# Five engine programs with a loop over 64 blocks, and the same programs written out in line

**Profile.** The page is one execution under the profiler, slowest core; times in us unless marked ns, Lnnn a source line. Parts: engine busy times, 40 slices in busy tenths (PEclk is TensorE's granted clock), DMA queues, the critical chain, the costliest instruction groups (busy, mean ns, idle before and its releaser), DMA issues.

```text
span 2613.6 us, 32227 instructions
## 1 busy us (share of the span) xinstructions
PE 2446.3 (94%) x8112; PEld 1498.9 (57%) x8112; DVE 2256.6 (86%) x2478; ACT 1755.5 (67%) x2402; POOL 1970.6 (75%) x1206
## 2 busy tenths in 40 slices
PE   0599999999999999999999999999999999999999
PEld 0365565656556565655656565565656556566643
DVE  0499989989888998989899998989999898999961
ACT  1477777767767776777677676767767676776731
POOL 6678788787878878787887877788787778855630
PEclk9899999999999999999999999999999999999999
DMA  2644453444445344444544443444445344444400
GB/s 61 164 114 123 113 139 108 129 111 130 107 112 138 106 127 115 126 111 119 132 112 124 112 135 101 120 131 113 124 112 136 100 122 129 113 122 115 123 34 1
DMA packets 195438, 298.23 MB, mean 114 GB/s; under 512 B 41342, under 2 KB 55934, under 8 KB 195196
## 3 DMA queue, kind: packets, MB, share of 16 engines
q1 hardware_dynamic: 175364, 292.16, 40.2%
q0 software_dynamic: 19968, 5.15, 2.4%
q10 hardware_dynamic: 8, 0.01, 0.0%
HBM read 287.33 MB, written 9.84 MB: 114 GB/s over the span
## 4 chain that ended last, share of the span: by engine, by line
POOL 50%; issue 22%; DVE 12%; PE 7%; ACT 5%; SPq 2%; DMA 1%; DVEq 0%; POOLq 0%; ACTq 0%
POOL p_lo L433 33%; POOL emb L422 17%; DVE prod L702 7%; PE acc L828 4%; ACT p_hi L538 3%; DVE prod L682 2%; ACT hid L508 2%; DVE d_lo L713 2%; PE acc L883 1%; DVE stage L708 1%; SPq L355 1%; DMA x_copy<-x_scratch 1%; PE hid L874 1%; PE hid L872 1%; SPq L338 1%
## 5 line engine op out<-in xcount | busy, mean ns | idle before, releaser
L433 POOL TENSOR_TENSOR p_lo<-prod,p_hi 128x1024 fp32r<-128x1024 f32 x576 | 1372.7, 2389 | 392.4 <-ACT p_hi L538 386.6
L702 DVE TENSOR_TENSOR prod<-hid,x_copy 128x1024 f32<-128x1024 f32 x1024 | 1227.3, 1214 | 120.2 <-POOL p_lo L433 65.2
L828 PE MATMUL acc<-prod,w_sb 128*128 128x512 f32 (+1 forms) x2688 | 1230.8, 594 | 0.1
L538 ACT ACTIVATE p_hi<-prod 128x1024 fp32r<-128x1024 f32 x576 | 608.2, 1056 | 266.0 <-DVE prod L702 261.0
L828 PEld LDWEIGHTS acc<-prod,w_sb 128*128 128x128 f32 (+1 forms) x2688 | 505.5, 190 | 465.7 <-issue 428.0
L508 ACT ACTIVATE hid<-acc,b_sb 32x512 f32<-32x512 f32 x1024 | 659.7, 644 | 136.9 <-DVE prod L702 112.0
L422 POOL DMA_INDIRECT emb<-tbl_in,ids_tile x624 | 597.1, 957 | 155.0 <-issue 129.1
L828 PE MATMUL acc<-p_hi,w_hi 128*128 128x512 f32 x1152 | 554.7, 481 | 0.8 <-ACT p_hi L538 0.8
L546 ACT ACTIVATE d_hi<-stage 128x512 fp32r<-128x512 f32 x512 | 305.6, 597 | 292.5 <-DVE stage L708 284.6
L828 PE MATMUL acc<-p_hi,w_lo 128*128 128x512 f32 x1152 | 451.5, 392 | 0.0
L828 PE MATMUL acc<-p_lo,w_hi 128*128 128x512 f32 x1152 | 367.9, 400 | 69.2 <-POOL p_lo L433 67.9
(11 more groups left out here) (34 smaller groups left out, 705.0 us busy)
## 6 DMA issues: line engine op xcount, KB each, us to landing
x_copy<-x_scratch SPq DMA_DIRECT2D x1280, 128.0 KB, 3.0
x_shift<-x_scratch SPq DMA_DIRECT2D x448, 234.0 KB
emb<-tbl_in,ids_tile POOLq DMA_INDIRECT x624
x_scratch<-x_t SPq DMA_DIRECT2D x64, 78.0 KB
x_scratch<-x_t SPq DMA_DIRECT2D x64, 40.0 KB
z_scratch<-z SPq DMA_DIRECT2D x32, 64.0 KB
x_copy<-w_split_in SPq DMA_DIRECT2D x1, 1664.0 KB
x_copy<-z_scratch SPq DMA_DIRECT2D x2, 768.0 KB, 5.4
```

The source lines that it names most:

```text
L433: nc.gpsimd.tensor_tensor(p_lo[:, at, :, :], prod[:, pos, :, :], p_hi[:, at, :, :].bitcast(F32), ALU.subtract).then_inc(lo_ready, 1)
L538: nc.scalar.activation(p_hi[:, index % P_RING, :, :], prod[:, pos, :, :], ACT.Copy).then_inc(hi_ready, 1)
L702: nc.vector.tensor_tensor(prod[:, slot, :, :], left.unsqueeze(1).to_broadcast([P, PAIR, COLS]), x_copy[:, r % XC, pair * PAIR:(pair + 1) * ...
L828: return nc.tensor.matmul(bank, w, rhs, start=first, stop=last)
```

**Timings so far.**

| what | value |
|---|---|
| time, median of 3 runs | 2617.18 us (2615.34 to 2617.51) |
| span of the profiled execution, first to last instruction | 2613.6 us |
| instructions in the trace | 32227 |
| TensorE matmul busy | 2446.3 us, 94% |
| VectorE busy | 2256.6 us, 86% |
| GpSimd busy | 1970.6 us, 75% |
| ScalarE busy | 1755.5 us, 67% |
| DMA queue of instructions: packets, moved | 85, 0.70 MB |
| mean granted TensorE clock | 0.996 |

**Reference program.**

```python
e = jnp.stack([tbl_f[ids[:, f]] for f in range(39)], axis=1)       # (2048, 39, 16)
h = e
for i, S in enumerate([128, 128, 128]):
    out = relu(einsum('bfd,bgd,fgs->bsd', e, h, W[i].reshape(39, h.shape[1], S)) + b[i][None, :, None])
    h, direct = (out[:, :64], out[:, 64:]) if i != 2 else (h, out)
    outs.append(direct)
z = sum(concatenate(outs, axis=1), axis=-1)                        # over the width
h = concatenate([z, dense_ctx], axis=1)
y = relu(relu(h @ W_top1 + b_top1) @ W_top2 + b_top2) @ W_top3     # (2048, 1)
```

**Patch.** The loops of SyncE, GpSimd, ScalarE, VectorE and TensorE are replaced by plain Python loops over all 64 blocks, so that every block is written out in each engine's program, and block numbers, wait values and addresses are constants everywhere. The order of work within each engine is the same. A helper that nothing called is removed.

```diff
@@ sync
-            for r in range(BPT):
-                step(r, r, 0)
-            with sp.Fori(1, TILES - 2) as t:
-                for j in range(BPT):
-                    step(t * BPT + j, 2 * BPT + j, t)
-            for r in range(BLOCKS - 2 * BPT, BLOCKS):
+            for r in range(BLOCKS):
                 step(r, r, r // BPT)
@@ gpsimd
-            for r in range(BPT):
-                step(r, r, 0)
-            with pool.Fori(1, TILES - 2) as t:
-                for j in range(BPT):
-                    step(t * BPT + j, 2 * BPT + j, t)
-            for r in range(BLOCKS - 2 * BPT, BLOCKS):
+            for r in range(BLOCKS):
                 step(r, r, r // BPT)
@@ scalar (vector and tensor alike, with dve.Fori and pe.Fori)
-            for r in range(BPT):
-                step(r, r, 0)
-            with act.Fori(1, TILES - 1) as t:
-                for j in range(BPT):
-                    step(t * BPT + j, 2 * BPT + j, t)
-            for r in range(BLOCKS - BPT, BLOCKS):
-                step(r, r, TILES - 1)
+            for r in range(BLOCKS):
+                step(r, r, r // BPT)
```

More of the change, by code:

```diff
@@ L282, in wait_contracted @@
                 eng.wait_ge(split_used if kind == "P" else whole_used, before)
-        def steps(eng, body):
-            for r in range(BPT):
-                body(r, r)
-            with eng.Fori(1, TILES - 1) as t:
-                for j in range(BPT):
-                    body(t * BPT + j, 2 * BPT + j)
-            for r in range(BLOCKS - BPT, BLOCKS):
-                body(r, r)
         @block.sync
```

**Forecast.** TensorE was taken to set the pace in the blocks, with VectorE's jump stalls reaching it as waits. Removing them was priced at 37 us, between 26 and 49: 2617 - 37 = 2580 us, range 2558 to 2600 us.

**After the run.** Change in run time: -0.48%.

The kernel written out takes 2603.03 us (median of 4 runs, 2602.81 to 2604.28), the one before 2616.26 us (4 runs, 2614.83 to 2617.51): a ratio of 0.9952, with a 95% interval of 0.9939 to 0.9964. It is faster by 13.2 us, where 37 us were forecast. The profiled span went from 2613.6 to 2601.3 us, and the trace from 32227 to 27067 instructions.

The account below looks back on a forecast made before the run.

Parts of the forecast that it names:

- TensorE sets the pace: In the blocks TensorE runs matmul after matmul, waiting almost only for GpSimd's low halves, 67.9 us in 83 waits.
- a stall of VectorE comes out as TensorE's waits for GpSimd: GpSimd's work hangs on VectorE's products through ScalarE, so VectorE's stall reaches TensorE a few microseconds later.
- the 13 unexplained waits of VectorE, 49.3 us: VectorE's waits for nothing the profile shows, once per jump from a loop pass's end to its beginning; written out, they go.
- lasted 3.99 us, while GpSimd and ScalarE waited behind it: One of VectorE's 13 jump stalls, said to have held up GpSimd and ScalarE too.
- the price taken between 26 and 49 us, 37: Gain from removing VectorE's jumps: 26 us low estimate, 49 us if the whole stall counts, 37 us taken between.
- The low end, 26 us: Later pass of four blocks 151.60 us, first pass 149.57 us; the difference, 2.03 us, times 13 jumps.
- Instructions, tiles, transfers and waits stay otherwise the same: Writing out removes only the jumps and the loop-counter arithmetic for wait values; no size given.
- the longer program may fall behind in its fetching: Slower case: one 5.0 us wait in each of 14 former passes gives 70 us back, about 2650 us; slower, chance 0.07.

**Why the prediction was right in direction and three times too large.**

The main cause: writing VectorE's program out removed 13 stalls of 3.8 us, of which only about 2 us each had reached TensorE, and it added late starts of 70 ns on VectorE, which took back two fifths of the gain (9.7 of 23.2 us in the 56 blocks that had been a loop). The kernel went from 2616.3 to 2603.0 us; with VectorE's waits put into another order, and nothing else changed, it went on to 2591.1 us. So of the 23.8 us by which the gain fell short of the 37 forecast, about 14 are the price of the stalls (23 us in place of 37) and about 10 the late starts.

- That TensorE sets the pace, and that a stall of VectorE comes out as TensorE's waits for GpSimd: right. The first block of each pass of four, the one behind the jump, went from a median of 40.71 to 38.72 us, and GpSimd's idle time at one jump shows the path (at its first two subtractions 1.51 and 0.48 us before, none after).
- That the 13 unexplained waits of VectorE, 49.3 us, are its jumps, and go: right. None is left with its program written out, and with VectorE's program alone written out, and its waits in the better order, the kernel took 2593.3 us, within 2.1 us of all five. The Trainium skill, "Runtime: NRT & Kernel Launch", section "Instruction fetch mechanics", says that a taken branch to code outside the window held by the engine has to wait for a DMA fetch of it. The trace agrees for VectorE: an instruction packet of 8 KB precedes each of the 13 starts, by some 2.4 us, and with VectorE's program alone written out the packets of that queue fell from 85 to 40. For TensorE's loop no gap in its matmuls shows.
- That one such stall "lasted 3.99 us, while GpSimd and ScalarE waited behind it", and the price taken between 26 and 49 us, 37: this step failed. In the stall of 3.99 us GpSimd waited only 1.99 us; through the first half it went on issuing gathers, so that half was never on the path, and the midpoint counted part of it. The low end, 26 us, had measured the path: the first pass, with no jump ahead of it, against a later one, 2.03 us a jump. The prediction even named the reason, GpSimd's gathers, and then did not go by it. With the order of waits mended the 56 blocks of the former loop fell by 23.2 us (from 2125.44 to 2102.26) and the kernel by 24.6; that this comes so near to 26 is in part luck, as some of it was won ahead of these blocks and behind them.
- "Instructions, tiles, transfers and waits stay otherwise the same": this step failed. The waits are the same, but with constants the late one of several stands on an instruction of its own ahead of the multiply: 93 ns from GpSimd's signal to VectorE's start, for 23. Putting it back on the multiply alone gained 11.9 us; putting more late waits on instructions of their own cost 15.0 us. Of the 12.9 us by which putting it back shortened the profiled span, 9.7 are in the 56 blocks that had been a loop, so that is about what this step cost; the rest was slow in the same way before.
- That the longer program may fall behind in its fetching, the way given to a slower kernel: it did not. The instruction queues moved 1.05 + 0.68 MB for 0.21 + 0.70, and TensorE's one unexplained wait in the blocks stayed one, 4.3 us for 5.0.

The gains of single engines do not add. Writing out all but VectorE took the kernel to 2599.4 us, below the whole change, with the 13 jumps still there: ScalarE's written-out program shortened the stalls to 2.3 us, and of that hardly anything reached TensorE (first block 38.87 us). With ScalarE's loop put back as well the stalls were 3.8 us again and the kernel at 2616.2 us.

**What to carry to other kernels.**

Price a removed stall by the idle time that it makes on the next engine of the path, not by its own length: here 2 of 4 us passed GpSimd's gathers. A change that turns wait values from registers into constants can move the late wait off the instruction; ask for the late wait where it ends up on the instruction itself, and read the step from signal to start before and after. Before writing out all engines, look which one has the unexplained waits: VectorE's program alone, with its waits in the better order, took off 23.2 us, and all five with that order 24.6.

**What the runs showed of the hardware.**

- The step from another engine's signal to VectorE's start took a median of 23 ns with the late wait on the multiply and 93 ns with it on an instruction ahead; on ScalarE's rounding 22 and 101 ns.
- VectorE's stall at a jump was not a constant of the code: with the same VectorE program it took 3.5 to 4.1 us in 12 of 13 passes of the kernel before and 1.9 to 2.7 us with ScalarE written out. VectorE came 2.2 to 2.6 us behind the instruction packet in both; the packet came earlier.
- One loop stalled and another did not: VectorE's jumps each had an instruction packet and a stall of their own, while in the run with VectorE alone written out, where the other four engines jump as before, ScalarE has no unexplained wait at all and TensorE's matmuls in the blocks only the one of 5.2 us at the start. With VectorE alone written out the packets of q14, the queue on which VectorE's came, fell from 85 to 40, so its loop was fetched again in each pass. Why only this one is open.
